# Values mixed once per four tiles, a gate by match-and-replace, and fp16 parts for the spread and two biases

**Profile.** How to read it: one execution, slowest core, us unless ns; L and a number is a source line. 1 busy time by engine, 2 the same in 40 slices (tenths; PEclk the granted TensorE clock), 3 DMA queues, 4 the chain that set the end, 5 groups by cost and what they waited for, 6 DMA issues and landing times.

```text
span 159.3 us, 4547 instructions; the slowest of 8 cores (157.4 to 159.3 us)
## 1 busy us (share of the span) xinstructions
PE 146.3 (92%) x1764; PEld 113.1 (71%) x1764; DVE 120.8 (76%) x329; ACT 96.0 (60%) x239; POOL 62.5 (39%) x84
## 2 busy tenths in 40 slices
PE   5999899999998999999996998899999789999970
PEld 4866465685666877876674676577998669999970
DVE  2778897968466794677699769848998999588663
ACT  3447898959547876577796888704359334333410
POOL 5289395999984459600678100100110000010001
PEclk9999999999999999999999999999999999999996
DMA  3010213014986000076000000000000000001001
GB/s 89 12 34 28 89 44 90 6 66 113 202 177 179 0 4 4 0 166 120 0 4 0 4 0 2 4 4 0 0 4 0 2 2 4 0 0 37 0 0 33
DMA packets 7039, 6.07 MB, mean 38 GB/s; under 512 B 739, under 2 KB 6378, under 8 KB 7018
## 3 DMA queue, kind: packets, MB, share of 16 engines
q1 hardware_dynamic: 6640, 5.64, 14.3%
q10 hardware_dynamic: 378, 0.14, 0.3%
HBM read 5.01 MB, written 0.77 MB: 36 GB/s over the span
## 4 chain that ended last, share of the span: by engine, by line
PE 60%; DVE 13%; issue 13%; ACT 8%; POOL 3%; POOLq 1%; DVEq 0%; ACTq 0%
PE T L1058 10%; PE O L1219 9%; ACT probs L973 7%; PE S L1192 7%; PE S L1183 6%; DVE neg_max L712 4%; PE T L1294 3%; PE T L1074 3%; PE S L1264 2%; PE S L1265 2%; PE S L1266 2%; POOL qp L500 2%; PE Y L1067 2%; DVE act L825 1%; PE Y L1064 1%
## 5 line engine op out<-in xcount | busy, mean ns | idle before, releaser
L712 DVE TENSOR_REDUCE neg_max<-S 128x1 f32<-128x512 f32 x64 | 41.1, 685 | 15.6 <-PE S L1192 15.4
L973 ACT ACTIVATE probs<-S,neg_max 128x512 f32<-128x512 f32 x64 | 43.4, 689 | 4.0 <-DVE neg_max L712 3.9
L1058 PE MATMUL T<-ident,probs 128*128 128x128 f32 x256 | 33.7, 273 | 2.0 <-issue 0.8
L1058 PEld LDWEIGHTS T<-ident,probs 128*128 128x128 f32 x256 | 28.7, 141 | 3.2 <-ACT probs L973 1.7
L981 ACT ACTIVATE probsT<-T 128x512 f32<-128x512 f32 x35 | 20.8, 600 | 16.8 <-PE T L1058 16.7
L471 POOL TENSOR_TENSOR stats<-stats,mhalf 128x2 f32<-128x2 f32 (+1 forms) x7 | 5.2, 746 | 54.4 <-DVE stats L601 54.4
L1016 ACT ACTIVATE act<-S,late_cols 128x256 f32<-128x256 f32 x30 | 14.2, 474 | 20.3 <-PE S L1266 19.6
L719 DVE COPY probsT<-T 128x512 f32<-128x512 f32 x29 | 19.8, 682 | 1.2 <-PE T L1058 1.2
L1183 PE MATMUL S<-k_stack,qc 96*32 96x512 f16 (+11 forms) x320 | 20.0, 339 | 0.7 <-ACT k_stack L964 0.4
L1219 PE MATMUL O<-probsT,v_pad 128*32 128x128 f32 x512 | 19.8, 278 | 0.2 <-ACT v_pad L1033 0.2
L1192 PE MATMUL S<-toep,qp 128*128 128x264 f16 (+23 forms) x128 | 18.5, 267 | 0.0
(11 more groups left out here) (202 smaller groups left out, 223.4 us busy)
## 6 DMA issues: line engine op xcount, KB each, us to landing
toep<-embedding_lines_dram SPq DMA_DIRECT2D x2, 192.0 KB
k_stack<-splits_dram SPq DMA_DIRECT2D x3, 128.0 KB, 2.5
q_stack<-splits_dram SPq DMA_DIRECT2D x3, 96.0 KB, 2.2
x_in<-in_L_attn_x SPq DMA_DIRECT2D x1, 256.0 KB, 3.3
splits_dram<-h_sb SPq DMA_DIRECT2D x1, 256.0 KB, 2.0
out_dram<-xn SPq DMA_DIRECT2D x2, 128.0 KB, 1.9
splits_dram<-act SPq DMA_DIRECT2D x1, 192.0 KB, 2.3
w<-in_L_ffn_sw SPq DMA_DIRECT2D x2, 64.0 KB, 3.8
```

The lines of the kernel that those rows point to most:

```text
L712: V.tensor_reduce(neg_max[:, t:t + 1], S[t % NS][:, :], AX, ALU.max, negate=True).then_inc(s_m, 1)
L973: A.activation(probs[:, t % NE, :], S[t % NS][:, :], ACT.Exp, bias=neg_max[:, t:t + 1], accum_out=sums[:, t:t + 1]).then_inc(s_e, 1)
L1058: last = pe.transpose(bank[:, t * P:(t + 1) * P], src[:, t, :], ident[:, :])
```

**Old kernel.**

- median of 3: 160.26 us (160.24 to 160.42)
- profiled execution, its own time: 161.07 us
- span of its cores: 157.4 to 159.3 us
- granted TensorE clock, mean of each core: 0.991 to 1.000
- busy, TensorE: 146.3 us (92%)
- busy, VectorE: 120.8 us (76%)
- busy, ScalarE: 96.0 us (60%)
- busy, GpSimd: 62.5 us (39%)

**Reference program.**

```python
def block(x):                                     # x: (8, 512, 128)
    x = x + layernorm(attention(layernorm(x)))
    return x + layernorm(experts(layernorm(x)))

def attention(x):
    Q, K, V = (heads(x @ W.T + b) for W, b in ((Wq, bq), (Wk, bk), (Wv, bv)))
    rel_emb = rel_table[clip(i - j + 127, 0, 254)]
    scores = (Q @ K.T + einsum('hid,ijd->hij', Q, rel_emb)) / sqrt(8)
    return merge(softmax(scores) @ V) @ Wo.T + bo

def experts(x):                                   # x: (tokens, 128)
    scores = softmax(x @ gw + gb)                 # 32 experts, 8 groups of 4
    group = sum(top_k(scores by group, 2))        # the 4 best groups stay
    indices = top_k(where(group kept, scores, -inf), 4)
    y = sum over the chosen e of scores[e] * ((silu(x @ w1[e] + b1[e]) * (x @ w3[e] + b3[e])) @ w2[e] + b2[e])
    return y + (silu(x @ sw1 + sb1) * (x @ sw3 + sb3)) @ sw2 + sb2
```

**Patch.**

- In the loop, `mix_values` is called only at every fourth step t, for the four steps up to it. The work is the same; four visits to TensorE's queue become one.
- The gate picks the four largest by VectorE's `max` and `match_replace`, which puts a mark in place of the values it is given, instead of comparisons, sums and scans. The mark of kept groups and chosen experts is then compared with, and multiplied by, the scores. The raw exponentials are ranked; the normalised shares are multiplied in at the end. `cwx` gets three plain copies of the weights, and the split in two fp16 parts is made after their transpose, one part by ScalarE, the other by VectorE.
- The softmax reciprocals are split in two fp16 parts on VectorE, and spread by two fp16 matmuls instead of one fp32 matmul.
- The bias of the output projection and that of the gate are held as two fp16 rows, and added by one fp16 matmul each; the rows are made once.
- GpSimd splits the experts' first weights between two of its query steps instead of behind them; ScalarE runs one small exponential ahead of the wait of the second gate.

```diff
@@ -62,6 +62,7 @@
 LAG = 4
 ROUNDS = HG * NT
 MIX = (16, 8, 16, 8)
+BURST = 4
 LAG_Y = 4
@@ -74,14 +75,16 @@
           logits=9, logit_max=8, gate_exp=9, gate=9, weightsT=16,
           output=20, rstd3=22)
 NORM_STEPS = {2: 4, 3: 2, 4: 2, 5: 2}
-GATE_ALSO = {9: 10, 10: 3, 11: 3, 12: 3, 13: 3, 14: 3}
-GATE_STEPS = {t: 2 for t in range(59, 65)}
+GATE_ALSO = {9: 3, 10: 2, 11: 1, 12: 1, 13: 1, 14: 2}
+GATE_STEPS = {t: 1 for t in range(59, TILES + LAG)}
 EARLY = 1
 ALSO_ACT = (47, 49, 59)
 PIECES = 6
 WARM = (3, 5, 1, 1, 2, 5)
 NA13 = 4
 CW_SCALE = 4096.0
+BIAS_SCALE = 2048.0
+ABSENT, GONE = -1.0, -2.0
 def on_act(t):
@@ -136,13 +139,12 @@
...
-        spread = sb("spread", [P, P])
+        spread = sb("spread", [P, P], F16)
...
@@ -183,20 +187,24 @@
...
-        recip_q = sb("recip_q", [P, HN // QT, QT])
+        recip_hl = sb("recip_hl", [P, 2, HN // QT], F16)
+        recip_q = sb("recip_q", [P, 2, HN // QT, QT], F16)
...
@@ -475,11 +484,15 @@
             pool.wait_ge(s_xn1, NT)
             mask(pool.memset(v_pad[:, :, :], 0.0))
             mask(pool.memset(rows[:, 0, :], 0.0))
-            mask(pool.memset(zeros[:, :], 0.0))
             mask(pool.memset(cwT_hl[CW_HI:, :], 0.0))
             mask(pool.memset(cwT[:, :], 0.0))
             mask(pool.memset(cwT[0:1, :], 1.0))
             mask(pool.memset(gt[:, :, :, :], 0.0))
+            mask(pool.memset(sel[:, :, :], ABSENT))
+            mask(pool.memset(bias_parts[:, :], 0.0))
+            mask(pool.memset(bias_scales[:, :], 0.0))
+            mask(pool.memset(bias_scales[0:1, :], 1.0))
+            mask(pool.memset(bias_scales[EXPERTS:EXPERTS + 1, :], 1.0 / BIAS_SCALE))
             assert count[0] == N_MASK, count[0]
             def content_queries(tiles):
@@ -531,10 +543,9 @@
                 pool.wait_ge(s_rc, n + 1)
                 if n:
                     pool.wait_ge(s_rb, n)
-                shape = [P, TILES // HALVES, QT]
-                pool.tensor_tensor(out=recip_q[:, :, :],
-                                   in0=recip[:, n * TILES // HALVES:(n + 1) * TILES // HALVES].unsqueeze(2)
-                                   .to_broadcast(shape),
+                shape = [P, 2 * HN // QT, QT]
+                pool.tensor_tensor(out=recip_q[:, :, :, :].rearrange("p k t i -> p (k t) i"),
+                                   in0=recip_hl[:, :, :].rearrange("p k t -> p (k t)").unsqueeze(2).to_broadcast(shape),
                                    in1=eye8[:, :].unsqueeze(1).to_broadcast(shape), op=ALU.mult).then_inc(s_rq, 1)
             pool.wait_ge(s_qc0, 1)
@@ -554,16 +565,15 @@
             pool.tensor_copy(bc_sel[:, :, :], eye32[:, :].unsqueeze(2).to_broadcast([P, EXPERTS, INTER])) \
                 .then_inc(s_sel, 1)
             content_queries(tiles_of(3))
-            for g in range(2, NT):
-                pool.wait_ge(s_qr2, g + 1)
-                position_queries(g, tiles_of(g))
+            pool.wait_ge(s_qr2, 3)
+            position_queries(2, tiles_of(2))
+            split_weights(0, s_w1)
+            pool.wait_ge(s_qr2, 4)
+            position_queries(3, tiles_of(3))
             reciprocals_by_query(0)
-            split_weights(0, s_w1, range(PIECES))
-            split_weights(1, s_w3, range(2))
-            rstd(1, blocks(0), 1)
-            split_weights(1, s_w3, range(2, 4))
-            rstd(2, blocks(0), 1)
-            split_weights(1, s_w3, range(4, PIECES))
+            split_weights(1, s_w3)
+            for n in (1, 2):
+                rstd(n, blocks(0), 1)
             reciprocals_by_query(1)
             for n in (1, 2):
                 rstd(n, blocks(1), 2)
@@ -723,12 +733,18 @@
             def reciprocals(n):
                 at = slice(n * TILES // HALVES, (n + 1) * TILES // HALVES)
                 dve.wait_ge(s_e, at.stop)
-                V.reciprocal(recip[:, at], sums[:, at]).then_inc(s_rc, 1)
+                if n:
+                    dve.wait_ge(s_rq, n)
+                step(V.reciprocal(recip[:, at], sums[:, at]))
+                step(V.tensor_scalar(recip_hl[:, 0, :], recip[:, at], CW_SCALE, None, ALU.mult))
+                V.scalar_tensor_tensor(recip_hl[:, 1, :], recip[:, at], CW_SCALE, recip_hl[:, 0, :], ALU.mult,
+                                       ALU.subtract).then_inc(s_rc, 1)
             def divide(n):
                 dve.wait_ge(s_rb, n + 1)
                 dve.wait_ge(s_ao, n + 1)
-                V.tensor_tensor(attnT[:, :], attn_raw, Y[:, 0:HN], ALU.mult).then_inc(s_at, 1)
+                V.scalar_tensor_tensor(attnT[:, :], Y[:, 0:HN], 1.0 / CW_SCALE, attn_raw, ALU.mult,
+                                       ALU.mult).then_inc(s_at, 1)
             def tokens(bank):
                 return bank.rearrange("p (t d) -> p t d", d=DIM)
@@ -754,32 +770,18 @@
                 V.tensor_reduce(gs[:, 0, :], Y[:, HN:HN + HT * EXPERTS].rearrange("p (t e) -> p t e", t=HT), AX,
                                 ALU.max, negate=True).then_inc(s_gm, 1)
-            def pick4(src, w, dst, tmp):
-
-                top, more, eq, place = tmp
+            def take4(src, dst, mark):
+
                 for t in range(HT):
                     last = V.max(top[:, t, 0:8], src[:, t, :])
                 yield from then(last)
-                fourth = top[:, :, 3:4].to_broadcast([P, HT, w])
-                V.tensor_tensor(more, src, fourth, ALU.is_gt)
-                yield from then(V.tensor_tensor(eq, src, fourth, ALU.is_equal))
-
-                V.tensor_reduce(gs[:, 2, :], more, AX, ALU.add, negate=True)
                 for t in range(HT):
-                    last = V.tensor_tensor_scan(place[:, t, :], eq[:, t, :], zeros[:, 0:w], -float(TOPK), ALU.add, ALU.add)
+                    four = top[:, t, :].rearrange("p (a b) -> p a b", a=2)[:, :, 0:TOPK]
+                    last = V.match_replace(dst[:, t, :], four, src[:, t, :], mark)
                 yield from then(last)
-                for t in range(HT):
-                    last = V.scalar_tensor_tensor(eq[:, t, :], place[:, t, :], gs[:, 2, t:t + 1], eq[:, t, :], ALU.is_le,
-                                                  ALU.mult)
-                yield from then(last)
-                yield from then(V.tensor_tensor(dst, more, eq, ALU.add))
             def gate_weights(n):
                 dve.wait_ge(s_ge, n + 1)
-                yield from then(V.reciprocal(gs[:, 1, :], gs[:, 4, :]))
-                yield from then(V.tensor_tensor(gate[:, :, :], gate[:, :, :],
-                                                gs[:, 1, :].unsqueeze(2).to_broadcast([P, HT, EXPERTS]), ALU.mult))
-
                 ng = HT * GROUPS
                 pairs = gate[:, :, :].rearrange("p t (g q) -> p (t g) q", q=PER_GROUP) \
                     .rearrange("p n (a c) -> p n a c", a=2)
@@ -789,31 +791,37 @@
                 V.tensor_tensor(big, pairs[:, :, :, 0], pairs[:, :, :, 1], ALU.max)
                 yield from then(V.tensor_tensor(both, pairs[:, :, :, 0], pairs[:, :, :, 1], ALU.add))
                 V.tensor_tensor(two[:, 0, :], big[:, :, 0], big[:, :, 1], ALU.add)
-                yield from then(V.tensor_tensor(two[:, 1, :], both[:, :, 0], both[:, :, 1], ALU.max))
-                yield from then(V.tensor_tensor(two[:, 3, :], two[:, 0, :], two[:, 1, :], ALU.max))
-                keep = gt[:, 3, :, 0:GROUPS]
-                yield from pick4(two[:, 3, :].rearrange("p (t g) -> p t g", t=HT), GROUPS, keep,
-                                 [gt[:, 4 + k, :, 0:GROUPS] for k in range(4)])
-
-                masked = gt[:, 1, :, :]
-                by_four = "p t (g q) -> p t g q"
-                yield from then(V.tensor_tensor(masked.rearrange(by_four, q=PER_GROUP),
-                                                gate[:, :, :].rearrange(by_four, q=PER_GROUP),
-                                                keep.unsqueeze(3).to_broadcast([P, HT, GROUPS, PER_GROUP]), ALU.min))
-                chosen = gt[:, 2, :, :]
-                yield from pick4(masked, EXPERTS, chosen, [gt[:, 4 + k, :, :] for k in range(4)])
+                V.tensor_tensor(two[:, 1, :], both[:, :, 0], both[:, :, 1], ALU.max)
+                yield from then(V.reciprocal(gs[:, 1, :], gs[:, 4, :]))
+                scores, marked = sel[:, :, 0:GROUPS + TOPK], sel[:, :, 12:12 + GROUPS + TOPK]
+                V.tensor_tensor(scores[:, :, 0:GROUPS], two[:, 0, :].rearrange("p (t g) -> p t g", t=HT),
+                                two[:, 1, :].rearrange("p (t g) -> p t g", t=HT), ALU.max)
+                yield from then(V.tensor_tensor(shares, gate[:, :, :],
+                                                gs[:, 1, :].unsqueeze(2).to_broadcast([P, HT, EXPERTS]), ALU.mult))
+                yield from take4(scores, marked, GONE)
+
+                masked, left = sel[:, :, 24:24 + EXPERTS + TOPK], sel[:, :, 60:60 + EXPERTS + TOPK]
+                for t in range(HT):
+                    kept = marked[:, t, 0:GROUPS].unsqueeze(2).to_broadcast([P, GROUPS, PER_GROUP])
```

(84 more changed lines are left out.)

**Forecast.** TensorE was taken to bound the kernel where the change acts. 160.3 - 0.3 (bursts) - 2.0 (fp16 matmuls) - 1.3 (second gate) - 0.6 (first gate) + 0.4 (longer paths) = 156.5 us, between 154.6 and 158.8.

**Outcome.** Run time went down by 0.75%.

The changed kernel takes 159.3 us, the kernel before 160.4 us beside it; the ratio is 0.9925, with a 95% interval of 0.9903 to 0.9947. So it is 1.2 us faster, not 3.8 us. One execution (173.4 us), in which the cores of one die ran at a lower clock (0.84 to 0.93), is left out of the ratio.

The account below looks back on a forecast made before the run.

Parts of the forecast that it names:

- the term for what stands against the gains: Longer paths: two more steps behind the reciprocals, GpSimd's doubled product, ScalarE ahead of VectorE for gate weights; 0.4 us added.
- one more small step: Behind the softmax reciprocals: two more steps lengthen the path, counted within the 0.4 us for all longer paths.
- the bursts: Attention loop: mixing costs about 0.94 us per 32 matmuls, hardly anything per visit; gathering visits gives perhaps 0.3 us.
- The strongest way to a slower kernel: Visits of 32 or 64 matmuls starve VectorE and ScalarE, 0.5 us for each of ten; 161.5 us, slower 0.08.
- the fp16 matmuls: Spread, projection bias and logits' bias, fp32 to fp16: 1.15 us saved each half, about 2.0 us reaching the end.
- the gate: VectorE instructions fall from 32 to 19, 2.2 us less per gate; TensorE gets 1.3 us back in the second.
- At the end of the attention loop: First gate: TensorE's waits there should shrink by 0.6 us.

**Why the prediction missed.**

The direction was right, the size was not: 156.5 us with a range from 154.6 to 158.8 us was forecast, and 159.3 us measured, 1.2 us below the kernel before instead of 3.8 us.

**The main cause: fills of new tiles ahead of the first queries.** The change adds five small fills on GpSimd (0.19 to 0.28 us each, one old fill is shorter and one is gone), ahead of the first content queries for TensorE. In the traced core the queries start 0.76 us later, TensorE's wait for them grows from 0.45 to 1.39 us (on the eight cores from 0.45 to 0.78 us before, to 1.16 to 1.79 us after), and on six of eight cores the granted clock falls to 0.50 (1.2 GHz) behind it until about 22 us. From the first score matmul to the pair of tiles t = 16 the changed kernel needs 18.4 us (middle value of the cores), the kernel before 16.2 us. With all six fills for the gate and the biases moved behind those queries (one of them stands ahead of the queries in the kernel before too), and nothing else altered, this stretch took 16.3 us and the changed kernel 157.5 us: 1.8 us less by the medians, 2.1 us by the ratios to the kernel before (0.979 instead of 0.9925). With four such fills added to the kernel before, and nothing else, that kernel went from 160.5 to 163.1 us, and seven of eight cores fell to the lower clock. What the clock costs can be read between cores. In the changed kernel the same stretch takes 18.4 to 18.8 us on the six cores that fell and 16.6 us on the two that did not, but these two also waited least (1.16 and 1.20 us). In the kernel before with four fills more, five cores with a wait of 1.83 to 1.85 us and a fall took 18.6 to 18.9 us, and one with the same wait and no fall 17.3 us. So the fall costs 1.4 to 1.8 us, and the longer wait the rest. The page TensorE: Matmul & The Clock Gate of the Trainium skill (Part 1) says that "the default state is throttled, and activity releases the throttle", with 1.2 and 2.4 GHz as the two levels; the trace agrees in the levels (0.50 and 1.00). How long a wait brings the fall is not settled by these runs: cores with 1.39 us fell, and one core with 1.83 us did not.

**The failed step** is the term for what stands against the gains. It was set at 0.4 us, for the longer paths behind the reciprocals and the gate weights. The fills stood in the diff, but were not priced; they cost 2.2 us in this stretch. They serve work that comes 25 us later or more, and what counted was not their length but their place in the queue: the first queries stand behind them. The trace of before had the rows for it: GpSimd waited only 0.19 us ahead of the queries on one core and not at all on the others, and TensorE waited for the queries already. The rest of the miss lies in the other terms: with the fills moved, the change is worth 3.0 us by the medians and 3.3 us by the ratio, where the forecast had 3.8 us net.

**A second omission nearly cancelled out.** The first half's new `tensor_scalar` for the fp16 parts was forecast as one more small step. It took 2.3 us instead of 0.18 us, because GpSimd now splits the first expert weights ahead of its last position query, and so that query (3.66 us) comes at this very time; TensorE waited 1.3 us for it. The page SBUF — State Buffer of the Trainium skill (Who interferes with whom) says that a VectorE instruction in a mode that uses both ports and a GpSimd instruction exclude each other, the later one waiting in full, and counts `tensor_scalar` among those that can enter such a mode. The trace agrees: the VectorE instruction ended as GpSimd's did. But the new order also gives time back: the expert weights are split earlier, out of the way of the second norm, for which TensorE waits 0.6 us instead of 1.3 us. With GpSimd's order of before restored in full and the fills moved, the wait for the reciprocals vanished, the wait for the norm rose to 1.8 us, and the time was 157.7 us against 157.5 us. In the trace of that run the attention loop behind t = 16 is up to 0.5 us shorter on seven cores, but on one the clock fell to 0.54 behind the wait for the norm, and that core, 1.4 us behind most others in this stretch, set the time. So the changed order costs at most 0.5 us in itself, and in the time the two orders are equal as far as these runs can tell.

**Nearly right: the bursts.** The argument was that mixing costs its own work and hardly anything for each visit, and that bursts gain 0.3 us. A burst of 64 matmuls takes 1.77 us, 0.89 us for 32, where 32 took 0.90 us before. With small steps again (on top of the moved fills) the kernel took 157.6 us, ratio 0.980 against 0.979, and its trace shows a gain of about 0.2 us for the bursts. The strongest way to a slower kernel, VectorE and ScalarE running dry in bursts, did not happen either.

**Right: the fp16 matmuls.** 1.15 us for each half was forecast; the spread fell from 0.63 to 0.31 us, the projection's bias from 0.62 to 0.11 us, the logits' bias from 0.36 to 0.03 us, together 1.16 us. How much of it reached the end in each half was not isolated by a run.

**Right in kind, too large: the gate.** Leaving out the expert products between them, the second gate's instructions took 5.4 us before and 2.6 us after, more saved than the 2.2 us forecast. But each match-and-replace is two instructions (0.08 and 0.18 us), and TensorE got back only 0.7 us of the forecast 1.3 us in the second gate: its waits for VectorE in that stretch fell from 1.75 us to 1.08 us, of which 0.77 us is a new wait, for the gate weights. TensorE asks for them ahead of the same block as before, and the gate's later steps are still placed one block at a time, so saved time inside the steps brings them little earlier; this is read from the rows, and no run tests it. At the end of the attention loop the waits fell from 1.22 to 0.85 us, 0.4 us instead of 0.6 us.

Together: from the pair t = 16 to the last pair of scores the changed kernel needs 62.4 us where the kernel before needed 63.4 us, and from there to the end 61.9 us instead of 63.9 us. That is a gain of 3.0 us; the fills ahead of the first queries took 2.2 us back, between 16 and 24 us.

**What to carry to other kernels.**

Price every new instruction by what stands behind it in its engine's queue, fills for later work above all: if the engine has no idle time ahead of its next urgent result, put them behind it. A delay of TensorE at a place where it already idles can cost more than its length, as the clock may fall behind it: here queries that came 0.8 us later on the traced core cost 2.2 us. When GpSimd's long instructions are moved, look which VectorE copies and tensor_scalars they will meet.

**What was unexpected of the hardware.**

- TensorE's clock fell from 1.00 to 0.50 behind a wait of 1.39 us, which left it busy for 0.61 us from 16 to 18 us. Across cores of one kernel the same wait did and did not bring the fall: in the kernel before with four fills more, core 5 waited 1.83 us and stayed at 1.00, core 6 waited 1.39 us and fell. With the fills moved and GpSimd's order of before restored, all eight cores waited 1.77 us at about 83 us, and one fell.
- A `tensor_scalar` of 128x32 elements took 2.29 us beside a GpSimd instruction and 0.18 us without.
